# Three products of a scan moved to GpSimd, and a new count of the PSUM banks in an MLP

### Which function is being tuned?

```python
def step(S, inp):
    qt, kt, vt, gt = inp
    S = S * jnp.exp(gt)[..., None] + kt[..., None] * vt[..., None, :]
    ot = jnp.einsum('bhk,bhkd->bhd', qt, S)
    return (S, ot)
Sf, o = jax.lax.scan(step, S0, (qh, kh, vh, gh))
...
o = (o - mu) * jax.lax.rsqrt(var + 1e-05)
o = jax.nn.silu(g) * o
x = x + o @ Wo
xn2 = rmsnorm(x, ln2_w)
x = x + jax.nn.silu(xn2 @ W1) * (xn2 @ W3) @ W2
```

### What does the change do?

In the second turn GpSimd makes `kv` of steps 4, 5 and 6, from `k_sb` in SBUF, the first two after the head roots' last operation and the third after the `qs` of step 4. These count a semaphore of their own. The MLP's bank number no longer has the batch added, so every batch begins in bank 0; its 13th use is bank 0 too. Both sums of a batch's MLP now come at the same place in VectorE's program, before the next turn's first step, and the next batch's first gate product waits for both.

```diff
-        mlp_bank = lambda c, n: M[(c + n) % NBANK]
+        BY_POOL = [U + 4, U + 5, U + 6]
+        def kv_made(eng, n):
+            if n in BY_POOL:
+                eng.wait_ge(s["kv_pool"], BY_POOL.index(n) + 1)
+            else:
+                eng.wait_ge(s["kv_ready"], n + 3 - len([m for m in BY_POOL if m < n]))
...
                 if b > 0 or u >= 2:
-                    sp.wait_ge(s["kv_ready"], b * U + (u + 1))
+                    kv_made(sp, b * U + u - 2)
...
+            def kv_product(a, u):
+                r = u % 2
+                pool.wait_ge(vr_in[r], a * 16 * U + 32 * (u // 2 + 1))
+                pool.wait_ge(s["st_ready"], a * 2 * U + (2 * u + 2))
+                nc.gpsimd.tensor_tensor(kv[:, r, :, :], vrep[:, r, :, :], pair_bc(k_sb[:, TOK(a)]),
+                                        ALU.mult).then_inc(s["kv_pool"], 1)
...
                     product(a, u)
-                if a == 1 and u == 4:
+                if a == 1 and u == 3:
+                    pool.wait_ge(s["head_dve"], HEAD_STEPS)
+                    kv_product(1, 4)
+                    kv_product(1, 5)
                     pool.wait_ge(s["w13_high"], 2)
                     mlp_weights(1, 2)
                     pool.sem_inc(s["prep_done"], 1)
+                if a == 1 and u == 4:
+                    kv_product(1, 6)
...
             def recurrence(a, u):
...
-                dve.wait_ge(s["kv_ready"], a * U + (u + 3))
+                kv_made(dve, a * U + u)
                 dve.wait_ge(s["qs_ready"], a * U + (u + 1))
...
-            def add_mlp(c, i):
-                dve.wait_ge(s["w2_ready"], c * 2 + (i + 3))
-                xt = xn[:, TILES(c, 2 * i, 2), :].rearrange("p t d -> p (t d)")
-                nc.vector.tensor_tensor(xt, mlp_bank(c, 2 * NF - 1 + i), xt, ALU.add).then_inc(s["xc_ready"], 1)
+            def add_mlp(c):
+                for i in range(2):
+                    dve.wait_ge(s["w2_ready"], c * 2 + (i + 3))
+                    xt = xn[:, TILES(c, 2 * i, 2), :].rearrange("p t d -> p (t d)")
+                    nc.vector.tensor_tensor(xt, M[(2 * NF - 1 + i) % NBANK], xt, ALU.add).then_inc(s["xc_ready"], 1)
...
                         if ahead == 0 and c is not None:
                             gated(c, 0)
-                            if c:
-                                add_mlp(c - 1, 1)
                 elif c is not None and m == 1:
                     gated(c, 0)
-                    if c:
-                        add_mlp(c - 1, 1)
...
                 if c and m == 0:
-                    add_mlp(c - 1, 0)
+                    add_mlp(c - 1)
...
             def gate_up_mlp(c, m):
                 if m == 0:
                     pe.wait_ge(s["an2lo_ready"], c * KC + KC)
-                    pe.wait_ge(s["xc_ready"], c * 2 + (1 if c else 2))
+                    pe.wait_ge(s["xc_ready"], c * 2 + 2)
...
-                if m == 1:
-                    pe.wait_ge(s["xc_ready"], c * 2 + 2)
...
-                    triple(pe, mlp_bank(c, 2 * m + i),
+                    triple(pe, M[(2 * m + i) % NBANK],
```

More of the change, by code:

```diff
@@ L249, in build_block @@
             scatter zero_slot zero_row bz_neg wv_mean wv_ready dve_max vt_ready vt_out0 vt_out1 w13_high prep_done vr_in0 vr_in1
-            k_bank a_bank kv_ready st_ready qs_ready gla_used oT_evac pool_turn act_turn tpo_ready sq_ready
+            k_bank a_bank kv_pool kv_ready st_ready qs_ready gla_used oT_evac pool_turn act_turn tpo_ready sq_ready
             head_dve on_ready tpb_ready gs_ready og_ready wo_ready xb_ready ms_ready
@@ L790, in next_banks @@
                 act.wait_ge(s["evac_act"], len(ACT_NTH) * (a + 1) + ACT_NTH[K_OUT])
-                act.wait_ge(s["kv_ready"], (a + 1) * U + 2)
+                kv_made(act, (a + 1) * U - 1)
                 fill_bank(K_BANK, k_sb, a + 1, "k_bank")
@@ L819, in gate_silu @@
                 act.wait_ge(s["hf_ready"], c * NF + (m + 1))
-                nc.scalar.activation(sg[HP[m], m % 2, :], mlp_bank(c, 2 * m)[0:FT[m][1], :], ACT.Silu).then_inc(s["sg_ready"], 1)
+                nc.scalar.activation(sg[HP[m], m % 2, :], M[2 * m % NBANK][0:FT[m][1], :], ACT.Silu).then_inc(s["sg_ready"], 1)
             def step_fn(a, b, c, m, u, n):
@@ L1064, in recurrence @@
                 r = u % 2
[L1065 to L1072, removed]
+                if a * U + u not in BY_POOL:
+                    dve.wait_ge(vr_in[r], a * 16 * U + 32 * (u // 2 + 1))
+                    dve.wait_ge(s["st_ready"], a * 2 * U + (2 * u + 2))
+                    if u == 0 and a == 0:
+                        dve.wait_ge(s["evac_act"], ACT_NTH[K_OUT])
+                    if u == 0 and a > 0:
+                        dve.wait_ge(s["k_bank"], a)
+                    nc.vector.tensor_tensor(kv[:, r, :, :], vrep[:, r, :, :], pair_bc(K_BANK),
+                                            ALU.mult).then_inc(s["kv_ready"], 1)
                 yield
-                dve.wait_ge(s["kv_ready"], a * U + (u + 3))
+                kv_made(dve, a * U + u)
                 dve.wait_ge(s["qs_ready"], a * U + (u + 1))
@@ L1210, in gated @@
             def gated(c, m):
-                up = mlp_bank(c, 2 * m + 1 if m < NF - 1 else 2 * m)
+                up = M[(2 * m + 1) % NBANK] if m < NF - 1 else M[2 * m % NBANK]
                 dve.wait_ge(s["sg_ready"], c * NF + (m + 1))
@@ L1290, in step_fn @@
                     split_low(n)
-                    add_mlp(c, 0)
-                    add_mlp(c, 1)
+                    add_mlp(c)
             turns(dve, step_fn)
@@ L1422, in w2_products @@
                 for t in (2 * (u - NF), 2 * (u - NF) + 1):
-                    last = triple(pe, mlp_bank(c, 2 * NF - 1 + u - NF)[:, (t % 2) * D:(t % 2 + 1) * D],
+                    last = triple(pe, M[(2 * NF - 1 + u - NF) % NBANK][:, (t % 2) * D:(t % 2 + 1) * D],
                                   [(h_mlp[HP[m], m, t * P:(t + 1) * P], w2[HP[m], m, :]) for m in range(NF)])
```

### What did one profiled run look like?

How to read it: one execution, slowest core, us unless ns; L and a number is a source line. 1 busy time by engine, 2 the same in 40 slices (tenths; PEclk the granted TensorE clock), 3 DMA queues, 4 the chain that set the end, 5 groups by cost and what they waited for, 6 DMA issues and landing times.

```text
span 518.5 us, 8829 instructions
## 1 busy us (share of the span) xinstructions
PE 435.8 (84%) x2181; PEld 258.3 (50%) x2182; DVE 309.4 (60%) x593; ACT 235.7 (45%) x529; POOL 290.5 (56%) x219
## 2 busy tenths in 40 slices
PE   2879877066978987998989899999999999999645
PEld 2333322032345424745636577677677677777412
DVE  5988898889998898738546333333333333333127
ACT  3556837013413131244445265565565656565302
POOL 5329944138888888866200066666666656657600
PEclk9999959575999998999999999999999999999958
DMA  8757779976545544259894456766666666664496
GB/s 243 250 170 235 282 288 320 330 236 221 177 131 164 160 162 150 83 192 378 268 273 99 164 83 109 116 107 110 112 104 116 106 102 109 105 104 53 51 286 218
DMA packets 73416, 90.29 MB, mean 174 GB/s; under 512 B 7752, under 2 KB 56488, under 8 KB 73384
## 3 DMA queue, kind: packets, MB, share of 16 engines
q1 hardware_dynamic: 53848, 66.05, 40.7%
q0 software_dynamic: 14448, 19.34, 21.8%
q10 hardware_dynamic: 5088, 4.50, 2.8%
HBM read 50.66 MB, written 39.21 MB: 173 GB/s over the span
## 4 chain that ended last, share of the span: by engine, by line
PE 45%; DMA 19%; DVE 15%; issue 9%; POOL 8%; ACT 3%; SPq 1%; POOLq 0%; ACTq 0%; DVEq 0%
PE mm_ps L328 25%; DMA y_scratch<-y,X 12%; PE sum_ps L328 8%; DMA vrep<-v_scratch 5%; POOL rows_scratch L621 4%; POOL qs L585 3%; DVE kv L1071 3%; DVE st L1079 2%; PE turn_ps L1412 2%; PE mm_ps L1526 2%; PE mm_ps L1565 2%; PE sum_ps L1390 2%; PE turn_ps L328 2%; DMA xn<-in_L_attn_x_dram 1%; DMA w_gu<-y_scratch 1%
## 5 line engine op out<-in xcount | busy, mean ns | idle before, releaser
L662 POOL DMA_INDIRECT y_scratch<-y,X x79 | 123.1, 1558 | 120.3 <-ACT y L915 75.0
L328 PE MATMUL mm_ps<-w_gu,xT 128*128 x474 | 102.6, 352 | 1.6 <-DVEq L1297 1.5
L585 POOL TENSOR_TENSOR qs<-st,q_sb 128x1024 f32<-128x1024 f32 x32 | 75.6, 2363 | 45.6 <-DVE st L1079 35.7
L1207 DVE TENSOR_TENSOR xT<-turn_ps,xT 128x256 f16<-128x256 f32 x79 | 33.5, 425 | 86.9 <-ACT xT L814 86.9
L328 PE MATMUL sum_ps<-wd,hT 112*128 x316 | 81.3, 380 | 0.0
L621 POOL DMA_INDIRECT rows_scratch<-rows,slot_u x64 | 64.6, 1009 | 22.7 <-issue 15.3
L1079 DVE TENSOR_TENSOR_SCAN st<-sum_ps,kv 128x512 f32<-128x512 f32 x64 | 75.3, 1211 | 1.4 <-POOL qs L585 0.3
L328 PE MATMUL mm_ps<-an2T,w 128*128 128x512 f16 x264 | 61.5, 385 | 4.1 <-DVE h_mlp L1216 2.2
L328 PEld LDWEIGHTS mm_ps<-w_gu,xT 128*128 128x128 f16 x474 | 46.0, 97 | 32.7 <-issue 2.7
L1302 DVE SCALAR_TENSOR_TENSOR h<-mm_ps,X,sl 128x224 f32<-128x224 f32 x79 | 35.6, 451 | 40.5 <-ACT sl L899 40.5
L1390 PE MATMUL sum_ps<-qs,sumk 128*32 128x512 f32 x128 | 38.8, 689 | 22.8 <-POOL qs L585 22.8
(11 more groups left out here) (186 smaller groups left out, 510.3 us busy)
## 6 DMA issues: line engine op xcount, KB each, us to landing
vrep<-v_scratch SPq DMA_DIRECT2D x64, 256.0 KB
rows_scratch<-zrow SPq DMA_DIRECT2D x20, 548.0 KB, 7.9
X<-rows_scratch SPq DMA_DIRECT2D x80, 137.0 KB, 2.5
w_gu<-y_scratch SPq DMA_DIRECT2D x16, 256.0 KB, 6.3
y_scratch<-zrow ACTq DMA_DIRECT2D x6, 640.0 KB, 8.6
w_gu<-in_L_ffn_gate_proj_dram SPq DMA_DIRECT2D x16, 224.0 KB, 5.6
w_gu<-in_L_ffn_up_proj_dram SPq DMA_DIRECT2D x16, 224.0 KB, 6.2
wd<-in_L_ffn_down_proj_dram SPq DMA_DIRECT2D x1, 3136.0 KB, 17.0
```

What stands on the lines that cost most here:

```text
L328: last = nc.tensor.matmul(out_ap, lhsT, rhs, start=(n == 0), stop=(n == len(pairs) - 1))
L585: nc.gpsimd.tensor_tensor(qs[:, u % 2, :, :], st[:, u % 2, :, :], pair_bc(q_sb[:, TOK(a)]), ALU.mult).then_inc(s["qs_ready"], 1)
L662: nc.gpsimd.indirect_dma_start(y_dram[u % 2], bass.IndirectOffsetOnAxis(ap=X[:, u, TOKEN_C:TOKEN_C + 1].bitcast(U32), axis=0), y[:, u, :], ...
L1207: nc.vector.tensor_tensor(xT[:, u % 2, 1, :, :].rearrange("p c n -> p (c n)"), PS[u % 2][:, 0:KC * P], xT[:, u % 2, 0, :, :].rearrange("p ...
```

### How long did it take before?

| | |
|---|---|
| median of 3 (lowest, highest) | 518.25 us (517.7, 519.99) |
| the profiled execution's own time | 520.54 us |
| its span | 518.5 us |
| granted TensorE clock, mean | 0.937 |
| PE / DVE / ACT / POOL busy | 84% / 60% / 45% / 56% |
| DVE L1071 `kv` x32, mean of one | 1211 ns |
| POOL L585 `qs` x32, mean of one | 2363 ns |
| DVE L1079 scan x64, mean of one | 1211 ns |
| the second turn's steps 4 to 7 | 105.64 to 124.02 us |

### What was predicted before the run?

The prediction took GpSimd's queue, from its product at 117.10 us after the second turn's row roots to 200 us, as the bound. Gains of 0.8 + 0.5 + 0.5 = 1.8 us gave 516.5 us, 8 times in 10 between 514.6 and 518.6.

### What happened to the run time?

Run time went down by 0.68%.

The changed kernel takes 515.7 us (median of 6, 515.39 to 516.88), the kernel before, timed with it, 519.64 us: ratio of the means 0.9932, 95% interval 0.9908 to 0.9957, so 3.5 us less (2.2 to 4.8). The profiled execution took 516.88 us, its span is 515.1 us.

The account below looks back on a forecast made before the run.

Parts of the forecast that it names:

- Where the path runs: Second turn: from its product at 117.10 us GpSimd works almost without a gap to 200 us, so the row roots' end counts.
- The row root is held by GpSimd's product of step 6: Second turn: VectorE's row root, beginning with two TENSOR_SCALARs, is held until GpSimd's product ends at 114.5 us.
- 0.8 us from the products: Second turn: the row roots end near 116.1 us instead of 116.9, and GpSimd's queue carries the 0.8 us gain on.
- 1.4 us more if the root is not held: Second turn: if GpSimd's product does not hold the row root, 1.4 us more are gained, giving 515.1 us.
- 2.6 us later on VectorE at the third turn's end cost nothing: VectorE's next product begins 2.6 us late, but GpSimd takes it only at 180.70; if it reached GpSimd's queue, about 519.1 us.
- 0.5 and 0.5 us from the boundaries: Next batch boundary: the 0.46 us wait goes; last one: 1.44 us go and about 0.9 come back; 0.5 us gained at each.
- The sum of 1.8 us: Whole kernel: the gain as 0.8 us from the row roots plus 0.5 and 0.5 us from two batch boundaries.
- 516.5 us: Predicted time of the whole changed kernel, 8 times in 10 between 514.6 and 518.6 us; within 0.5% given 0.66.

### Why was the prediction right in its direction and too small?

The main cause: GpSimd's queue, which orders the second to fourth turns, begins earlier. GpSimd, idle there for 9.88 us before, makes two of the k-times-v products that stood between VectorE's scans, so the scans end sooner and with them the row roots of the second turn, by 1.12 us. And two waits of TensorE at the MLP's batch boundaries go, worth 1.20 us together. Up to the experts 1.96 us were gained in one pair of profiles and 1.99 in another (193.00 and 192.96 against 191.04 and 190.97, counted from one event). Another 0.3 us lies outside the profiled span, in every run, with its cause open. With the products alone the kernel took 518.02 us (1.8 us less, 0.9 to 2.6) and with the banks alone 518.3 us (0.6 less, from 1.6 less to 0.4 more), against 519.48; both together took 515.7 against 519.64 (3.5 less, 2.2 to 4.8). The halves add up to 2.4 us, less than 3.5 but within the intervals.

- *Where the path runs.* The forecast said that GpSimd's order from its product at 117.10 us on is the path, so that only the end of the row roots counts. Right for the second turn: its product at 109.43 us stayed, the one at 117.10 came at 115.89, and the later ones followed. It left out that in the third and fourth turn the path can pass to TensorE's output product and the row roots behind it: the kernel before already waits 0.49 us for them at 210.41, and with two products on GpSimd the wait was 1.76 us.
- *The row root is held by GpSimd's product of step 6.* Right: its first TENSOR_SCALAR took 1.02 us and ended with that product; with that product left on VectorE it took 0.17 us. The Trainium skill, "SBUF — State Buffer", "Who interferes with whom", says that a DVE operation in a 2-port mode, which `tensor_scalar` can enter, and GpSimd exclude each other for a whole instruction. These rows agree with it; in which mode the operation ran no run here shows.
- *0.8 us from the products.* The roots gained 1.12 us, since GpSimd's product of step 6 ended at 114.09 us and not at 114.5; the weight part ahead of it had ended at 109.12, not 109.6. Of this 0.76 us reached GpSimd's last product. That the term came out near 0.8 is chance: the step it lacked is TensorE's clock. In the third turn the granted clock averaged 0.62 around the output product (1.00 before), which took 5.87 us instead of 3.72, and GpSimd waited 0.50 us for the row roots that followed from it. The repeated run of the change shows the same wait; with the products alone the clock stayed at 1.00 there, and 1.89 us reached GpSimd's last product.
- *1.4 us more if the root is not held.* Wrong. With the third product left on VectorE the root wasn't held and the roots came 0.91 us earlier still, but 0.18 us were left at the experts, and the time was 516.13 us (515.7 with three products; the difference is within the noise). The fourth turn's output product took 5.82 us with a granted clock of 0.62, and GpSimd waited 1.76 us.
- *2.6 us later on VectorE at the third turn's end cost nothing.* Right: with the banks alone VectorE's product was 2.67 us late and GpSimd's 0.07.
- *0.5 and 0.5 us from the boundaries.* About right: 0.48 and 0.72 us. At the last one 0.83 us came back before the first gate product and not 0.9, and the 1.44 us went whole, with the first two gate products without a gap. The bank number and the place of the two sums were changed together, and no run separates them.
- *The sum of 1.8 us.* This is the step that failed. The trace has 1.96 us up to the experts, but the time fell by 3.5 us (2.2 to 4.8), and by 3.6 (2.4 to 4.9) when repeated. The sum left out everything behind the attention. There the span is shorter by 1.35 us in the first pair of profiles and by 0.67 in the second, with at most 0.2 of it in the experts. In the first pair up to 1.0 is how the last scatter-adds fell; in either pair 0.5 lies in the loads for the last sums. A further 0.3 us is the time outside the span. None of these has a shown cause.
- *516.5 us.* That the predicted time is only 0.8 us from the measured 515.7 is luck: the gain was put 1.7 us too small, and it was counted from 518.25 us, a median of three runs, where six gave 519.64. By ratio the change is 0.7% faster, which the forecast had given 0.24, against 0.66 for within 0.5%; the interval (0.4 to 0.9%) touches both.

### What carries over to other kernels?

Ask what a moved operation does to the next short chain of small operations on the engine that it left: here a product on GpSimd held VectorE's root chain for 0.85 us, and leaving that one where it was cost nothing that could be measured (516.13 against 515.7 us). Where one engine's queue is the path, a wait elsewhere of 2.4 us can be free, and one of 0.46 us behind the end of that queue is not. And a gain of a microsecond is safe only past the next stretch where TensorE's clock can differ; compare the same output product in both traces before adding it up.

### What did the hardware show that was not expected?

- The same 16 output matmuls took 3.72 us with the granted clock at 1.00 and 4.4 to 5.9 us where part or all of them ran at the low level. In the second turn they took 4.4 to 4.6 us in all the traces. Which later turn was hit differs between kernels but repeats for one: the kernel before had it in the fourth turn in both of its traces (4.82 and 4.73 us), the change in the third and fourth in both of its own (5.87 and 5.84, 5.41 twice); with the products alone in neither, although TensorE had waited as long for GpSimd (2.71 and 2.72 us) ahead of the third turn's.
- A TENSOR_SCALAR of 128x4 elements on VectorE took 1.02 us beside a GpSimd product and 0.17 us without one. VectorE's scans, of which one source is in PSUM, were not held: four took 4.56 us while GpSimd worked, and two in the kernel before 2.34 us.
- The time at which the unchanged front part ends moved from 95.93 to 98.92 us between executions, nearly what the change is worth.
- The time outside the profiled span was 2.0 to 2.1 us for the kernel before and 1.7 to 1.8 us with products on GpSimd, in every run. A comparison of spans alone misses this 0.3 us.
